# First attention: the phi product as one fp32 product, the split products side by side, and the scores of two heads in every second slot

## The edit

`phi` is stored once, in fp32, and the product `at` is one fp32 matmul for each of its two parts (256 and 128 columns) in place of three fp32r matmuls each; the VectorE instruction that made `phi_lo` is gone. The output product `wo` moves up to stand right behind the projections, so the fp32r products follow each other in each slot; the transposes of `o` follow it in every slot. The scores of heads `c-2` and `c-1` are computed together in even slots, and none in odd ones, for which `qk` has four buffers in place of two.

```diff
-        qk = sb("qk", [P, 2, 2, T])
+        qk = sb("qk", [P, 4, 2, T])
-        phi_hi = sb("phi_hi", [P, 2, 2, T], F32R)
-        phi_lo = sb("phi_lo", [P, 2, 2, T], F32R)
+        phi = sb("phi", [P, 2, 2, T])
...
-                if c % 2 == 0 and live(i, c - 5):
-                    transpose_o(i, c - 5)
-
-                if live(i, c + 1) and h == H - 1:
-                    need(pe, z1_ready, i, H, c)
-                    transpose_xn(i, c // H + 2, qk_ps[0])
-
-                n = c - 1
-                if live(i, n):
-                    need(pe, qk_copied, i, H, n + 1)
-                    if n % 2 == 0:
-                        need(pe, sc_ready, i, H // 2, n // 2)
-                    for b in range(T // BS):
-                        s0 = (n % 2) * 2 * BS + (b % 2) * BS
-                        last = nc.tensor.matmul(sc_ps[(b // 2) * BS:(b // 2 + 1) * BS, s0:s0 + BS],
-                                                qk[:, n % 2, 0, b * BS:(b + 1) * BS],
-                                                qk[:, n % 2, 1, b * BS:(b + 1) * BS], start=True, stop=True)
-                    last.then_inc(sc_done, 1)
-
-                n = c - 2
-                if live(i, n):
-                    need(pe, phi_ready, i, H, n + 1)
-                    need(pe, at_ready, i, H, n)
-                    for out, keys, queries in ((slice(0, T), slice(0, P), slice(0, T)),
-                                               (slice(T, T + P), slice(P, T), slice(P, T))):
-                        for m, (l, r) in enumerate(((phi_hi, phi_hi), (phi_hi, phi_lo), (phi_lo, phi_hi))):
-                            last = nc.tensor.matmul(at_ps[:, out], l[:, n % 2, 1, keys], r[:, n % 2, 0, queries],
-                                                    start=m == 0, stop=m == 2)
-                    last.then_inc(at_done, 1)
-                if c % 2 == 1 and live(i, c - 5):
-                    transpose_o(i, c - 5)
-
-                if c % 2 == 1 and live(i, c - 3):
-                    need(pe, prob_ready, i, H // 2, (c - 3) // 2 + 1)
-                    if live(i, c - 1):
-                        need(pe, v_ready, i, H // 2, (c - 1) // 2 + 1)
-                    for h2 in range(2):
-                        last = nc.tensor.transpose(v_ps[:, h2 * P:(h2 + 1) * P], prob[:, 2 * h2:2 * h2 + 2, :],
-                                                   ident[:])
-                    last.then_inc(pt_done, 1)
...
                 n = c - 6
                 if live(i, n):
...
+                if live(i, c - 5):
+                    transpose_o(i, c - 5)
+
+                if live(i, c + 1) and h == H - 1:
+                    need(pe, z1_ready, i, H, c)
+                    transpose_xn(i, c // H + 2, qk_ps[0])
+
+                if c % 2 == 0 and live(i, c - 2):
+                    need(pe, qk_copied, i, H, c)
+                    need(pe, sc_ready, i, H // 2, (c - 2) // 2)
+                    for n in (c - 2, c - 1):
+                        for b in range(T // BS):
+                            s0 = (n % 2) * 2 * BS + (b % 2) * BS
+                            last = nc.tensor.matmul(sc_ps[(b // 2) * BS:(b // 2 + 1) * BS, s0:s0 + BS],
+                                                    qk[:, n % 4, 0, b * BS:(b + 1) * BS],
+                                                    qk[:, n % 4, 1, b * BS:(b + 1) * BS], start=True, stop=True)
+                    last.then_inc(sc_done, 1)
+
+                n = c - 2
+                if live(i, n):
+                    need(pe, phi_ready, i, H, n + 1)
+                    need(pe, at_ready, i, H, n)
+                    for out, keys, queries in ((slice(0, T), slice(0, P), slice(0, T)),
+                                               (slice(T, T + P), slice(P, T), slice(P, T))):
+                        last = nc.tensor.matmul(at_ps[:, out], phi[:, n % 2, 1, keys], phi[:, n % 2, 0, queries],
+                                                start=True, stop=True)
+                    last.then_inc(at_done, 1)
+
...
-                    need(act, sc_done, i, H, c - 1)
-                    nc.scalar.copy(qk[:, c % 2], qk_ps[c % 2][:]).then_inc(qk_copied, 1)
+                    need(act, sc_done, i, H // 2, c // 2 - 1)
+                    nc.scalar.copy(qk[:, c % 4], qk_ps[c % 2][:]).then_inc(qk_copied, 1)
...
                     need(dve, phi_joined, i, H, n + 1)
                     need(dve, at_done, i, H, n - 1)
-                    nc.vector.tensor_scalar(phi_hi[:, n % 2], phi_raw[:], PHI_TOP, None, ALU.min)\
-                      .then_inc(phi_hi_ready, 1)
-                    need(dve, phi_hi_ready, i, H, n + 1)
-                    nc.vector.scalar_tensor_tensor(phi_lo[:, n % 2], phi_raw[:], PHI_TOP, phi_hi[:, n % 2].bitcast(F32),
-                                                   ALU.min, ALU.subtract).then_inc(phi_ready, 1)
+                    nc.vector.tensor_scalar(phi[:, n % 2], phi_raw[:], PHI_TOP, None, ALU.min).then_inc(phi_ready, 1)
...
-                    need(dve, sc_done, i, H, c)
+                    need(dve, sc_done, i, H // 2, c // 2)
```

More of the change, by code:

```diff
@@ L149, in attention_a @@
         phi_joined = sem("phi_joined")
-        phi_hi_ready = sem("phi_hi_ready")
         phi_ready = sem("phi_ready")
@@ L311, in step @@
                     last.then_inc(v_done, 1)
-                if c % 2 == 0 and live(i, c - 5):
+                n = c - 6
+                if live(i, n):
+                    need(pe, ot_ready, i, H, n + 1)
+                    if n % H == 0:
+                        need(pe, y_sum, i, 1, n // H)
+                    if n % 4 == 0:
+                        pe.wait_ge(w_lo_ready, n % H + 4)
+                    for t in range(TT):
+                        for m, (l, r) in enumerate(((ot_hi, wo_hi), (ot_hi, wo_lo), (ot_lo, wo_hi))):
+                            last = nc.tensor.matmul(wo_ps[:, t], l[:, n % 2, t * P:(t + 1) * P], r[:, n % H],
+                                                    start=n % H == 0 and t == 0 and m == 0,
+                                                    stop=n % H == H - 1 and m == 2, skip_group_check=True)
+                    last.then_inc(wo_done, 1)
+                if live(i, c - 5):
                     transpose_o(i, c - 5)
@@ L363, in step @@
                                      start=False, stop=True).then_inc(num_done, 1)
-                n = c - 6
-                if live(i, n):
[L367 to L377, removed]
                 n = c - 4
```

## The program it belongs to

```python
# x: (16, 256, 256); H = 16 heads of K = 128; blocks of BS = 64 tokens
q_b, k_b, v_b = (proj(Wq), proj(Wk), proj(Wv))
scores = jnp.einsum('bhntk,bhnsk->bhnts', q_b, k_b) * SCALING
attn = jax.nn.softmax(scores.astype(jnp.float32), axis=-1).astype(dt)
local = jnp.einsum('bhnts,bhnsk->bhntk', attn, v_b)
phi = lambda z: jnp.clip(jax.nn.elu(z * ps + pb) + 1.0, 0.0, 10.0)
phi_q = phi(q_b)
phi_k = phi(k_b)
def step(carry, xs):                      # over the blocks
    S, Z = carry
    pk, vn, pq = xs
    S = S + jnp.einsum('bhtk,bhtv->bhkv', pk, vn)
    Z = Z + pk.sum(axis=-2)
    num = jnp.einsum('bhtk,bhkv->bhtv', pq, S)
    den = jnp.maximum(jnp.einsum('bhtk,bhk->bht', pq, Z), EPS)[..., None]
    return ((S, Z), (num / den).astype(dt))
S0, Z0 = zeros
_, glob = jax.lax.scan(step, (S0, Z0), (phi_k, v_b, phi_q))
hybrid = (local + glob).reshape(b, H, t, K).transpose(0, 2, 1, 3).reshape(b, t, H * K)
return hybrid @ Wo + bo
```

## Where the time went without the edit

| | before |
|---|---|
| time, median of 3 runs | 2540.98 us (2538.11 to 2544.62) |
| profiled execution, span | 2537.6 us |
| PE busy (matmul) | 2181.2 us, 86% |
| PEld busy (weight load, overlaps PE) | 2008.2 us, 79% |
| DVE / ACT busy | 1834.9 us, 72% / 1312.6 us, 52% |
| `a_phi_hi` (L532), mean of one | 427 ns, x256 |
| `a_phi_lo` (L535), mean of one | 692 ns, x256 |

### One profiled run, no edit

The page is one execution under the profiler, slowest core; times in us unless marked ns, Lnnn a source line. Parts: engine busy times, 40 slices in busy tenths (PEclk is TensorE's granted clock), DMA queues, the critical chain, the costliest instruction groups (busy, mean ns, idle before and its releaser), DMA issues. The chain is left out here.

```text
span 2537.6 us, 47674 instructions
## 1 busy us (share of the span) xinstructions
PE 2181.2 (86%) x17028; PEld 2008.2 (79%) x17028; DVE 1834.9 (72%) x3824; ACT 1312.6 (52%) x2657; POOL 280.1 (11%) x134
## 2 busy tenths in 40 slices
PE   6999999999999999999999997999556666546998
PEld 5998998998998998998999996888445555435887
DVE  6777777777777677677677775655499999993555
ACT  6666666666666666666666663333434443322332
POOL 0000000000000000000000000000165555530000
PEclk9999999999999999999999998999777888768999
DMA  4000000000000000000000002111454444411111
GB/s 148 2 14 14 1 14 14 1 14 14 1 14 14 1 14 14 2 14 14 2 14 14 2 10 75 34 33 42 107 121 100 101 107 99 109 43 35 40 44 33
DMA packets 65157, 94.38 MB, mean 37 GB/s; under 512 B 9537, under 2 KB 59601, under 8 KB 62929
## 3 DMA queue, kind: packets, MB, share of 16 engines
q1 hardware_dynamic: 64976, 91.62, 13.5%
HBM read 70.63 MB, written 20.97 MB: 36 GB/s over the span
## 5 line engine op out<-in xcount | busy, mean ns | idle before, releaser
L418 ACT COPY a_qk<-a_qk_ps 128x512 f32<-128x512 f32 x256 | 150.2, 587 | 375.2 <-PE a_qk_ps L265 375.2
L543 DVE TENSOR_TENSOR a_ot_lo<-a_lo_ps,a_ot_hi 128x256 fp32r<-128x256 f32 x256 | 108.6, 424 | 294.9 <-ACT a_ot_hi L427 294.9
L1504 DVE TENSOR_TENSOR_SCAN b_state<-b_decay,b_kv 128x512 f32<-128x512 f32 x128 | 212.7, 1729 | 0.6 <-issue 0.4
L265 PE MATMUL a_qk_ps<-a_xt_hi,a_wq_hi 128*128 128x256 f32 x512 | 167.8, 328 | 43.7 <-issue 40.3
L420 ACT ACTIVATE a_ez<-a_qk_ps,a_phi_b,a_phi_s 128x512 f32<-128x512 f32 x256 | 201.4, 787 | 0.0
L429 ACT ACTIVATE a_z<-a_qk_ps,a_phi_b,a_phi_s 128x512 f32<-128x512 f32 x256 | 201.0, 785 | 0.0
L1031 ACT ACTIVATE f_act_g<-f_gate_ps,f_gate_s 128x512 f32<-128x512 f32 x96 | 65.9, 686 | 249.8 <-PE f_up_ps L982 246.2
L462 ACT ACTIVATE a_num<-a_num_ps,a_rden 128x128 f32<-128x128 f32 x512 | 160.0, 363 | 63.4 <-DVE a_rden L569 60.7
L535 DVE SCALAR_TENSOR_TENSOR a_phi_lo<-a_phi_raw,a_phi_hi 128x512 fp32r<-128x512 f32 x256 | 177.3, 692 | 8.8
L528 DVE SCALAR_TENSOR_TENSOR a_phi_raw<-a_ez,a_z 128x512 f32<-128x512 f32 x256 | 174.4, 681 | 0.0
L1282 POOL TENSOR_TENSOR b_state<-b_state,b_q 128x2048 f32<-128x2048 f32 x32 | 157.0, 4906 | 155.5 <-DVE b_state L1504 155.5
(11 more groups left out here) (244 smaller groups left out, 7456.4 us busy)
## 6 DMA issues: line engine op xcount, KB each, us to landing
b_kv<-b_values SPq DMA_DIRECT2D x16, 2048.0 KB, 12.7
f_x<-x SPq DMA_DIRECT2D x16, 512.0 KB, 4.6
a_x_ln<-in_L_attn_a_x_dram SPq DMA_DIRECT2D x16, 256.0 KB, 3.4
a_x_res<-in_L_attn_a_x_dram SPq DMA_DIRECT2D x16, 256.0 KB, 3.0
x<-a_y SPq DMA_DIRECT2D x16, 256.0 KB, 2.2
x<-f_y SPq DMA_DIRECT2D x8, 512.0 KB, 3.1
b_x_ln<-x SPq DMA_DIRECT2D x16, 256.0 KB, 2.8
b_values<-b_v SPq DMA_DIRECT2D x16, 256.0 KB, 2.4
```

Of the source, the lines that this page charges most:

```text
L265: last = nc.tensor.matmul(out, l(k), r(k), start=start and k == 0 and m == 0, stop=k == KT - 1 and m == 2)
L418: nc.scalar.copy(qk[:, c % 2], qk_ps[c % 2][:]).then_inc(qk_copied, 1)
L1504: nc.vector.tensor_tensor_scan(state[:, n % 2, m:m + 2].rearrange("p v t -> p (v t)"), decay[:, n % 2].rearrange("p v t -> p (v t)"), kv[: ...
```

## Measured

Change in run time: -1.5%.

| | before | after |
|---|---|---|
| time, median | 2540.96 us (2538.11 to 2544.62) | 2503.36 us (2501.24 to 2504.87) |
| ratio, 95% interval | | 0.9852 (0.9838 to 0.9866) |
| profiled span | 2537.6 us | 2500.8 us |

What follows compares the result with a forecast made beforehand. TensorE was taken to bound attention a. A gain of 0.11 to 0.17 us a pair, 14 to 22 us over 128 pairs, with 3 to 5 us given back, took about 2541 us less 13 to 2528 us, range 2508 to 2543.

Steps and rivals of the forecast that it cites:

- The direction and the place: In attention a, the change acts through TensorE's order; faster by over 0.3% given 0.62, within 0.3% 0.26, slower 0.12.
- the price of the scores: On TensorE, fp32 costs about 1.73 ns a column, so four 64-column score matmuls take 0.44 us.
- an even slot's loss: Even slots on TensorE go from 1.14 us to 1.54, or up to 0.06 more: 0.40 to 0.46 us lost.
- The saving in an odd slot: In odd slots on TensorE, 1.23 us for pause, scores and `at` becomes 0.66: 0.57 us saved.
- the 0.09 us ahead: In odd slots, 0.09 us goes before the scores start: 0.21 us from the last projection where 0.12 is the pitch.
- with a doubt, 0.06 behind: In even slots, 0 to 0.06 us more is lost if a pause behind the scores stays.
- The pair of slots: One even and one odd slot together gain 0.11 to 0.17 us; 128 pairs gain 14 to 22 us.
- Six fp32r matmuls for one fp32 product: In `at` on TensorE, this replacement is nearly an even trade; the gain is one pause less.
- Moving the output product: Grouping `wo` behind the projections is priced at nothing: three `num` matmuls and their follower show no pause.
- 3 to 5 us given back: Later scores crowd VectorE's softmax chain and `lo` in shorter slots, and head 15 saves less: 3 to 5 us lost.
- The feared chain of ScalarE and VectorE: Odd slots too short for this chain: TensorE waits 0.3 us a pair, 38 us against 18 gained, giving 2560 us.

## Looking back

### Why the prediction was wrong

**The direction and the place were right, the size was not.** The forecast was 13 us saved, 2528 us; the kernel went from 2540.96 to 2503.36 us, 37.6 us saved. The main cause of the gain is that TensorE goes into the score matmuls, whose weights are 64 wide among products with weights 128 wide, and out of them once in two slots in place of twice, and each such group costs about 0.32 us beyond its work. With the scores merged alone, the kernel took 2511.32 us against 2539.13, 28 us less. With the whole change, but the two heads' scores parted inside their slot by two transposes that stood there already, it took 2524.05 us in place of 2503.36.

**The step that failed was the price of the scores.** The forecast took fp32 at 1.73 ns a column from 130-column matmuls with weights 128 wide, and so put four 64-column score matmuls at 0.44 us; it booked an even slot's loss, where the second head's scores now stand too, at 0.40 to 0.46 us. The even slots grew by 0.24 us, and with the scores merged alone by 0.27. A head's work is 0.27 us, and the rest of the 0.39 us seen from the first score row to the next product is paid once a group. The saving in an odd slot, forecast at 0.57 us, was nearly right (0.61). Before, a group of scores cost 0.59 us in an odd slot: 0.09 ahead of it, 0.39 for itself, 0.11 more on `at` behind it (0.75 against 0.64 us). Take 0.27 of work away and 0.32 us is left for the group itself. The forecast saw only the 0.09 us ahead and, with a doubt, 0.06 behind. The pair of slots gained 0.37 us (odd -0.61, even +0.24), not 0.11 to 0.17.

**Why a group has that price** is settled for its front by a run that gave the score matmuls weights 128 wide: the pause ahead went from 0.09 us to nothing (transposes to scores 0.31 to 0.22 us), on the same tiles and semaphores; in the odd slots, where the scores follow fp32r products, the projections ahead went from 1.60 to 1.51 us. For the other 0.23 us, 0.12 in the group and 0.11 behind it, no run shows that the width is the reason; that they are paid once a group is what the merged and the parted scores show. The same run shows why 1.73 ns a column was the wrong rule: a full-width fp32 matmul took 0.22 us for 64 columns, as for 130, and the kernel 2610.61 us. The narrow ones take 0.07 us each (0.27 over four). Whether the narrow ones gain by the smaller weight load or by two of them side by side, no run here tells. The Trainium skill, "TensorEngine Tiling (Array Packing)", Key Properties, says that a change of tiling mode drains TensorE; this trace agrees on the way in, with the 0.09 us that go when all weights have one width, and leaves the way out open.

**Six fp32r matmuls for one fp32 product was forecast as a nearly even trade, and is.** The six take 0.64 us without scores ahead, the fp32 product 0.65. Phi whole alone still brought 13.5 us (2525.61 against 2539.13), of which the slots explain 0.5 us a batch, 8 us, by a cheaper step into `num` and `wo`, and the loop's edge the rest (in that trace's attention a TensorE ran at half clock for 34 us in all, before for 48); VectorE's 178 us less of work did not show.

**Moving the output product was priced at nothing. That is right for standing fp32r products together, wrong for the whole.** With phi whole, `num` and `wo` together take 1.36 us in an even slot with `wo` behind `num` and 1.38 with it moved. What the edit brought is in one slot of 16: with `wo` moved and the transposes of `o` done earlier, the slot of head 15 fell from 6.78 to 6.03 us, 12 us in 16 batches. In the traces the transposes do it: ScalarE no longer stands for them ahead of `a_ot_hi`, so `a_xt_hi`, `a_xt_lo` and `a_ot_lo`, for which `lo` waits, all end earlier; no run has them alone. The forecast had it the other way, 3 to 5 us given back in this slot and in the shorter odd ones. And with `wo` moved alone, the transposes left late in odd slots, the kernel took 2599.56 us, 60 us more than before: TensorE then reaches `lo` before VectorE has left the shared PSUM bank.

**The feared chain of ScalarE and VectorE did not bind.** The forecast's strongest way to a loss was that TensorE would wait for them 0.3 us in every pair of slots. An odd slot took 4.33 us with no idle row of PE in it. These are all of TensorE's waits in 1000 us of the kernel after (released by, us in total, times, longest): 11 loop edges and 10 slots of head 15.

```profile
PE a_qk_ps L263 <- issue: 35.0, 11, 3.4
PE a_lo_ps L379 <- DVE a_ot_lo L533: 10.2, 10, 1.0
```

**The parts do not add up.** Alone, merging gave 28 us and phi 13.5; the kernel with all but the merging took 2512.84 us, so merging on top of the other parts gave 9.5 (11.3 with each kernel against the before timed beside it). The slot of head 15 explains some of it, since the merging and the earlier transposes both shorten it and only one of them can: merging alone took 0.59 us off it, 9 us in all, and on top of the rest nothing. Another part is TensorE's clock, which drops at the loop's edge. Its mean over an execution was 0.929 with the full change and 0.928 to 0.932 with the scores merged alone, but 0.934 to 0.937 before and 0.932 to 0.937 with the merging undone. The four executions of that last kernel stand in the order of their clocks: 2507.46 us at 0.937, 2511.92 at 0.936, 2513.75 at 0.934, 2520.38 at 0.932. In the profiled attention a TensorE ran at half clock for 48 us before, 65 after and 72 with the scores merged alone. So part of what the merging saves is lost again to the clock; why the kernels with merged scores show more of the low clock stays open.

### What to carry to other kernels

A group of TensorE matmuls with narrow weights among products with wide ones has a price of its own, here about 0.3 us, of which part shows on the neighbours and not on the group; that the width is the reason is shown for the 0.09 us ahead. Price a small matmul by the difference between two heads' worth of it in one group and one head's, not by the columns of larger ones. Before moving a product up, ask what it was covering: `wo` stood between two users of one PSUM bank, and its time there was not lost. In the slot of head 15 TensorE still stands 1.02 us for `a_ot_lo`, which VectorE does behind the next batch's `a_xt_lo`; no run has the two in the other order.

### What the runs showed that I had not expected

At the edge of each loop pass TensorE stands for about 3 us ("issue"), and then runs at half speed for a while. Busy time by engine with granted clock (the figure behind POOL's), before and then after:

```profile
821.00:824.00 3.00, 0.41 (x4) 0.22 (x2) 2.14 (x4) 0.71 (x3) 0.00 (x0) 1.00 0.02 5
824.00:826.00 2.00, 1.86 (x10) 1.87 (x11) 0.00 (x0) 0.00 (x0) 0.00 (x0) 0.62 0.04 8
826.00:828.00 2.00, 2.00 (x11) 2.00 (x11) 0.00 (x0) 1.12 (x2) 0.00 (x0) 0.52 0.00 0
828.00:830.00 2.00, 2.00 (x23) 1.76 (x22) 0.50 (x2) 1.05 (x3) 0.00 (x0) 1.00 0.00 0
```

```profile
893.00:895.00 2.00, 0.00 (x0) 0.00 (x0) 0.63 (x2) 0.00 (x0) 0.00 (x0) 0.80 0.00 0
895.00:897.00 2.00, 1.85 (x8) 1.86 (x9) 0.00 (x0) 0.00 (x0) 0.00 (x0) 0.50 0.03 8
897.00:899.00 2.00, 2.00 (x12) 2.00 (x11) 0.00 (x0) 0.82 (x2) 0.00 (x0) 0.50 0.00 0
899.00:901.00 2.00, 2.00 (x11) 2.00 (x11) 0.00 (x0) 0.45 (x1) 0.00 (x0) 0.50 0.03 8
901.00:903.00 2.00, 2.00 (x26) 1.71 (x25) 0.69 (x2) 1.09 (x3) 0.00 (x0) 0.99 0.00 0
```

A granted clock of 0.50 is the 1.2 GHz level. TensorE had been idle just before in both cases, and in full stretches of 2 us PE issues 11 or 12 matmuls in place of the 23 and 26 once the clock is back. The two slots of an edge come to about 14.1, 15.6 or 16.9 us, with no half clock in them, 3.4 us of it, or 6.8. Before, 2 of 14 edges were of the first kind and none of the third; after, none and 3; with the scores merged alone, 1 and 6. The mean edge is 0.34 and 0.56 us longer in these two kernels with merged scores, given back in each batch, and it makes single parts of 10 us hard to tell apart.

The other surprise is the price of a small fp32 matmul: 0.22 us for 64 columns with weights 128 wide, 0.07 with weights 64 wide. The Trainium skill, "TensorEngine Tiling (Array Packing)", Instruction Overhead, says that a matmul with one column has the latency of one with 60. Here the distance from start to start, for fp32 with full-width weights, is the same for 64 columns as for 130, so it is flat beyond that 60; each of these matmuls also has weights of its own to load, and no run tells the two apart.
